# A graph kernel on one core: slots past the last possible pair left out, an empty block dropped in both layers, and a wait of TensorE taken away

## The edit

The number of blocks comes from the 449 possible pairs: NB = 113 in both layers. Block 112 has one slot in the scatters and gathers of GpSimd (its other three slots are still computed), and block 113 is gone from every loop. The tables keep their 456 slots, and the second layer keeps its 19 groups: the conditions of a group go by NG * B = 114. The waits count the DMAs that are issued. TensorE's wait for VectorE's presets on entering the second layer is taken away.

```diff
 def layer0(nc, g, m, a):
-    NB = K // U
+    SLOTS = T + NT - 1
+    NB = -(-SLOTS // U)
...
             for b in range(B):
-                n = len(range(b, blocks, B))
+                n = sum(min(U, SLOTS - j * U) for j in range(b, blocks, B))
                 if n:
-                    engine.wait_ge(row_out[b], 16 * U * n)
+                    engine.wait_ge(row_out[b], 16 * n)
...
-                for u in range(U):
+                for u in range(min(U, SLOTS - j * U)):
                     k = j * U + u
                     pool.indirect_dma_start(
...
-            for b in range(B):
-                pool.wait_ge(row_out[b], 16 * U * len(range(b, NB, B)))
+            scattered(pool, NB)
...
 def attend(nc, g, m, a):
-    NB = K // U
+    SLOTS = g.T + g.NT - 1
+    NB = -(-SLOTS // U)
...
-                for u in range(U):
+                for u in range(min(U, SLOTS - off * U)):
...
-                middle = B <= off < NB + B
+                middle = B <= off < NG * B + B
...
-                if b == 5 and off < NB:
+                if b == 5 and off < NG * B:
...
-                    dve.wait_ge(xl_in[k], (i + (off - 1) // RING + 1) * (16 * U))
+                    dve.wait_ge(xl_in[k], 16 * sum(min(U, SLOTS - q * U) for q in range(k, off, RING)))
...
         def _(pe):
-            pe.wait_ge(preset, 5)
             numbers_of = {}
...
                 if b == 1 and middle:
-                    pe.wait_ge(scored, (grp - 1) * B + B)
+                    pe.wait_ge(scored, min(grp * B, NB))
```

More of the change, by code:

```diff
@@ L1167, in attend @@
     W = P + 2 * H
-    assert NB % B == 0 and K == NG * GS
+    assert K == NG * GS
     with ExitStack() as ctx:
```

## The computation

```python
# layer 0: mean over neighbours, one matmul, residual, layer norm
agg = segment_sum(x[dst], src) / (deg + 1e-6)
x = layernorm(x + relu(concat([x, agg], 1) @ W + b))
# layer 1: attention over edges (4 heads of 32), a further loop at each node
#          whose attributes are the mean of the attributes that come in
s = leaky_relu(x_l[src] + x_r[dst] + e @ W_e)
alpha = softmax over the edges of a node of sum(s * att)
x = layernorm(x + sum of x_l[src] * alpha + bias)
```

## Where the time went without the edit

| | us |
|---|---|
| three timed runs, median | 1480.98 |
| three timed runs, lowest and highest | 1479.98, 1482.34 |
| the profiled execution | 1481.07 |
| its span, first to last instruction | 1479.0 |
| first layer: the fifth part's first load leaves | 656.97 |
| second layer, from ScalarE's first one-hot to the last addition | 803.4 to 1440.0 |
| mean granted TensorE clock, share of full speed | 0.933 |

### One profiled run, no edit

One profiled execution on the slowest core, in us unless ns is written; L12 is line 12 of the kernel. 1 busy time (PEld: TensorE's weight loads), 2 busy tenths in 40 slices (PEclk: granted clock), 3 DMA queues, 4 the chain that ended last, 5 costly groups with the idle time before them and its releaser, 6 DMA issues. The chain is left out here.

```text
span 1479.0 us, 33421 instructions
## 1 busy us (share of the span) xinstructions
PE 1158.1 (78%) x8811; PEld 1040.1 (70%) x8811; DVE 1017.9 (69%) x2386; ACT 835.1 (56%) x2266; POOL 951.6 (64%) x947
## 2 busy tenths in 40 slices
PE   5876768878878878867897888887887888888860
PEld 3866757867877877856665787877777787777740
DVE  6342246656655675656646888888988888898866
ACT  4765535544544546627345865666666666666515
POOL 1777777776775767760007577777777777777504
PEclk9998879999999999989998999999999999999985
DMA  3433255544554545635111333333333333333101
GB/s 98 119 110 94 84 161 162 163 144 143 165 153 124 164 143 176 190 105 141 43 49 50 108 100 91 100 104 93 100 99 100 99 99 99 96 97 101 42 1 43
DMA packets 177449, 160.97 MB, mean 109 GB/s; under 512 B 23342, under 2 KB 145034, under 8 KB 177272
## 3 DMA queue, kind: packets, MB, share of 16 engines
q1 hardware_dynamic: 148088, 100.83, 23.7%
q0 software_dynamic: 29184, 58.01, 13.1%
HBM read 127.11 MB, written 34.39 MB: 109 GB/s over the span
## 5 line engine op out<-in xcount | busy, mean ns | idle before, releaser
L400 POOL DMA_INDIRECT sorted_rows<-row,place_idx x456 | 463.1, 1016 | 192.4 <-issue 167.2
L1259 POOL DMA_INDIRECT xl<-xl_rows,src_idx x436 | 445.7, 1022 | 149.0 <-issue 130.2
L485 ACT COPY row<-ps_x 125x512 f32<-125x512 f32 x114 | 66.7, 585 | 261.4 <-PE ps_x L877 235.0
L1538 PE MATMUL ps_cs<-w_e,attr_t 128*125 128x128 f32 x912 | 186.6, 288 | 0.6 <-issue 0.6
L1539 PE MATMUL ps_cs<-src_sum,onehot_ct 128*125 x912 | 185.9, 288 | 0.0
L680 DVE SCALAR_TENSOR_TENSOR onehot_s<-column,pair_bucket,row_in 128x128 f32<-128x128 f32 x488 | 138.6, 345 | 27.5 <-DMA row_in<-sorted_rows 16.0
L877 PE MATMUL ps_x<-x_nodes,onehot_t 128*125 x912 | 131.2, 290 | 29.4 <-issue 29.3
L1538 PEld LDWEIGHTS ps_cs<-w_e,attr_t 128*125 128x125 f32 x912 | 148.0, 203 | 0.8 <-issue 0.8
L877 PEld LDWEIGHTS ps_x<-x_nodes,onehot_t 128*125 128x125 f32 x912 | 117.2, 198 | 44.6 <-issue 44.3
L1272 ACT ACTIVATE apart<-column,dst_lo 125x128 f32<-125x128 f32 x456 | 145.4, 394 | 5.2 <-PEq L965 5.2
L1539 PEld LDWEIGHTS ps_cs<-src_sum,onehot_ct 128*125 128x125 f32 x912 | 147.1, 203 | 0.0
(11 more groups left out here) (333 smaller groups left out, 2305.6 us busy)
## 6 DMA issues: line engine op xcount, KB each, us to landing
row_in<-sorted_rows SPq DMA_DIRECT2D x135, 264.0 KB
attr<-in_ea SPq DMA_DIRECT2D x456, 62.5 KB
attr_c<-in_ea SPq DMA_DIRECT2D x456, 62.5 KB
sorted_rows<-row,place_idx POOLq DMA_INDIRECT x456
xl<-xl_rows,src_idx POOLq DMA_INDIRECT x456, 3.3
xl_rows<-x_nodes SPq DMA_DIRECT2D x5, 320.0 KB, 2.5
out<-x SPq DMA_DIRECT2D x4, 320.0 KB
sorted_rows<-x SPq DMA_DIRECT2D x5, 66.0 KB, 2.0
```

The costliest lines, as they stand in the source:

```text
L400: pool.indirect_dma_start(out=m.sorted_rows.rearrange("p k w -> (p k) w"), out_offset=bass.IndirectOffsetOnAxis(ap=m.place_idx[:, k:k + 1] ...
L1259: pool.indirect_dma_start(out=xl[off % RING][:, u, :], out_offset=None, in_=m.xl_rows, in_offset=bass.IndirectOffsetOnAxis(ap=m.src_idx[:, ...
L1538: pe.matmul(out, attr_t[off % 2][:, u, :], m.w_e[:], start=True, stop=False)
```

## On the chip

New time over old: 0.9935, so faster.

| | before | after |
|---|---|---|
| median us (8 runs each) | 1480.49 | 1469.16 |
| lowest to highest | 1468.24 to 1482.34 | 1462.58 to 1475.26 |
| profiled execution, and its span | 1481.07, 1479.0 | 1469.52, 1467.7 |
| mean granted clock | 0.933 | 0.938 |

The changed kernel takes 0.9935 of the time of before [0.9914, 0.9956], by the ratio 9.6 us less (6.5 to 12.7). The medians and the two profiled executions both lie 11.3 us apart. The forecast was 8.7 us, 1472.3. The direction and the order of size are right; the table by stages shows which terms carried it, and that part of the 11.3 us is luck of single executions.

The account below looks back on a forecast made before the run. Limits differ by stage: GpSimd's scatters at the first layer's end, VectorE and the group chain in attention. Terms 3.8 + 1.7 + 3.2 = 8.7 us, from 1481.07 to 1472.4 (1472.3 against the median); range 1469 to 1477.

Parts of the forecast that it names:

- Part 1: First layer: three scatters fewer before the fifth part's first load, so it and all behind it come 3.8 us sooner.
- rival B: First layer: the clock holds over TensorE's shorter pause, 1.3 us more gain, 1471.0 us; chance 0.10.
- same slow start: First layer's fifth part: after TensorE's 6.0 us pause the clock falls and returns as before, no gain and no loss.
- Part 2: Start of attention: without TensorE's wait for the presets, turns and VectorE's first use come sooner, 1.7 us (1.25 to 2.15).
- Part 3: End of attention: block 113's work and one message block go, 0.9 + 2.3 = 3.2 us, bounds 2.1 to 4.
- The first piece: Step before attention's last group: VectorE drops block 113's four operations, 0.9 us sooner at the scans.
- The block step: Attention's last group: five message blocks instead of six, one block taking 2.31 us on the path.
- the fill steps: End of attention: filling matmuls come one step earlier; a clock fall one step sooner would cost 1.1 us in all.
- rival D: Attention's groups fall out of their better pattern, 1.4 us per group; 12 more groups give 1489 us; chance 0.11.

Follow-up runs that it names:

- l0_scatters_only: Kernel before with only the seven scatters past slot 448 left out in the first layer, block 113 still computed; 1476.31 us, ratio 0.9978.
- l0_block_only: Kernel before with block 113 gone from the first layer, but all four slots of block 112 still scattered; 1480.66 us, ratio 1.0018.
- only_layer0: Kernel before with the first layer's edits alone: slots end at 449, block 113 gone; 1477.12 us, ratio 0.9995.
- after_again: The changed kernel run once more, unaltered, twelve runs; 1470.51 us, ratio 0.9948 to the kernel before.
- fills_late: keep_clock without the 24 matmuls on zeros in the first layer; 1471.72 us, ratio 0.9951 to the kernel before.
- keep_clock: Changed kernel with matmuls on zeros in TensorE's pauses (first layer, middle stage's end, attention's start and last group); 1462.81 us, ratio 0.9901 to the kernel before.
- fills_early4: fills_late with four blocks of attention gathered early instead of five, and 24 fills instead of 30 at the middle stage's end; 1467.26 us, ratio 0.9928.
- only_preset: Kernel before with only TensorE's wait for VectorE's presets taken away; 1475.48 us, ratio 0.9989.
- only_layer1: Kernel before with the second layer's slot edits alone, TensorE's wait for the presets kept; 1476.77 us, ratio 0.9987.
- early4: Changed kernel with four blocks of attention gathered ahead in the middle stage instead of five; 1468.10 us, ratio 0.9936 to the kernel before.
- keep113: Changed kernel with block 113 still computed in the first layer, only its scatters and block 112's three left out; 1468.44 us, ratio 0.9950.

## Afterwards

### Why the prediction was right, and where its sizes were off

**Part 1, forecast 3.8, measured 3.6 to 3.7 (2.2 to 3.1 in three profiles).** The mechanism is shown by l0_scatters_only against l0_block_only. Off the 3.86 us of three scatters go 0.2 to 0.3 us, as the load leaves 2.98 to 3.08 us after the scatter that is now the last, where it left 2.80 after the empty one. The step had this delay as a possibility and kept 3.8. By the Trainium skill (DMA: Bandwidth & Descriptors, Anatomy of one DMA — SWDGE (gpsimd) path) the full slot would land an estimated 0.15 us later, a term of 3.7; only_layer0's 3.68 and l0_scatters_only's 3.60 agree. After_again, fills_late and keep_clock have 3.98, 3.58 and 4.47 us from scatter to load instead of 2.98 to 3.08, with the same bytes. Between the scatter's start and the load the DMA queues of these three carry something that those of the other seven without the three scatters don't: a transfer of 16 KB that begins in between and that the profile marks as instructions. Queues of after_again from 649.50 to 653.48 (packets, MB, share):

```profile
q0 software_dynamic: 64, 0.13, 10.3%
q8 instruction: 1, 0.02, 1.5%
```

The pause of TensorE was forecast at 6.0 us and was 5.70, and the clock fell over it: rival B (it holds) did not come about in any profile without fills, not even with 4.65 us in l0_scatters_only. The forecast's "same slow start" was wrong in its size, as the half clock over the work was 3.0 us shorter, and that bought little: 43 us into the part VectorE's additions were 0.4 us ahead. In keep_clock the clock was held over the pause and fell in the dense work instead, so the 1.3 us of that rival were not to be had in this way.

What the prediction had no term for is the rest of the way. I wrote that all behind the load moves by 3.86. It did not: the fifth part was 1.79 us shorter and the stage between the layers 1.38 us longer, and by chance they nearly cancel. The first is the second stretch of half clock that before had and after had not, luck as shown above. Of the second, 0.4 us are GpSimd's twenty gathers (27.42 us from the start of the first to the end of the last before, 27.80 in after; 28.50 in after_again). The rest lies ahead of them, where GpSimd waits for SyncE and SyncE for the last table store to land. That wait before and after (engine, what for: total, times, longest), and what the DMA queues carry from the store's issue to its landing, before (770.59 to 773.20) and after (764.98 to 769.00):

```profile
SPq L965 <- DMA xl_rows<-x_nodes: 2.1, 1, 2.1
...
SPq L965 <- DMA xl_rows<-x_nodes: 3.5, 1, 3.5
...
q1 hardware_dynamic: 656, 0.33, 44.0%
...
q1 hardware_dynamic: 656, 0.33, 28.1%
q8 instruction: 1, 0.02, 2.0%
```

SyncE waited 1.4 us longer for the same store of 320 KB, and a 16 KB load of instructions ran beside it. This goes together in all fourteen profiles: the six that have such a load within the store waited 3.5 to 4.0 us, the eight that haven't waited 2.1. Nor does it look like luck. With block 113 in the first layer the load starts 55.2 to 56.4 us after that layer's end and is over before the store's packets begin, about 59 us after it (six profiles of six). Without block 113 it starts at 58.8 to 60.4 us, beside the store, in six of eight. The other two have fills on TensorE: keep_clock, whose 24 extra matmuls in the first layer nearly make up for block 113's, has it at 56.8, and fills_early4 at 66.3. So it seems that fewer instructions ahead of the store move the load of the next ones into it, and that the 0.9 us ahead of the gathers are a price of the change. No run moved that load alone. That it belongs to TensorE's instructions is suggested by keep_clock and not shown.

**Part 2, forecast 1.7, measured 2.5 to 3.0.** This is the term that was mis-sized, and its upper bound of 2.15 was wrong too. The early work on TensorE did what was said: ScalarE's first attribute copy comes 3.82 us after its first row (forecast about 4, before 6.1). That is exactly 2 x (1.28 + 0.63), which the prediction gave as 3.9, so that by its own rows the bound was 2.28. The bound then took the sums to follow 2.15 us sooner, with 0 to 0.9 off for a clock that comes back late against the work. But the clock came back earlier against it. Before, the half clock stood from 800.7 to 814.3, when VectorE's first addition was 0.8 us away. After, it stood from 794.2 to 807.9, so that it ended 8.3 us after the stage's first row for 10.9 before. It also began earlier against the stage's first row, as TensorE's last work of the stage before ended 7.6 us ahead of that row (799.58 - (800.29 - 8.27)) instead of 5.8 (803.40 - (808.40 - 10.78)). In only_preset that was not so: TensorE's work ended 5.8 us ahead of the first row, as in before, and half clock ended 7.7 us behind the row all the same. In the five profiles that keep the wait and turn late it ended 9.4 to 10.9 us behind, in the five without the wait and without fills 7.3 to 8.3. So it was the earlier turns that brought the full clock sooner, and neither the first layer's edits nor the earlier idle stretch is needed.

The Trainium skill (TensorE: Matmul & The Clock Gate, What's actually happening) says that the throttled state is the default and that activity releases it. From that I had drawn that an early thin start buys no earlier full clock, and weighed the lower end, 1.25. The page's sentence fits what was measured, my conclusion from it does not.

**Part 3, forecast 0.9 + 2.3, measured 0.96 + 3.7 (2.0 in after_again, 2.1 in only_layer1).** The first piece came out as worked out in three profiles of the changed end without fills (after, after_again, early4), but in only_layer1 it was 0.2 and in keep113 -0.5, so it is not certain. The block step is 2.31 to 2.32 us, as forecast. The surplus of 1.4 in after lies in the closing steps: before, the adds behind block 106 came after 5.26, 3.37, 2.54, 2.32, 2.32, 2.49 and 2.31 us, in after after 5.18, 2.44, 2.31, 2.31, 2.32 and 2.32. The clock was low from 1418.5 to 1428.7 before and from 1412 to 1415.4 after, so the half clock fell on more of the sums before. After_again, at half clock for 10.2 us again, has the 3.37 us step again, and one at 3.02; early4 has 16.89 us, as after. So the surplus of 1.4 is luck too: it is there in two profiles and not in two (keep113 has 17.94). I had the fill steps moving the fall earlier as a loss of up to 1.1 us. In after and after_again the clock fell 0.9 us behind the add of block 106, where it had fallen 0.2 us ahead of it, so no loss is seen. With the clock held, the piece was 15.9 to 16.0 us in all four kernels with these fills. Only_preset, which has all its blocks, has 0.8 us less than before there, so this much can come without any edit of the end.

**The middle, and rival D.** From block 0's addition to block 112's it took 589.64 us before and 589.33 after, and 586 to 593 in all but l0_block_only (595.7). Five steps were over 9.3 us in before, five in after and six in after_again; rival D needed six more and did not come about. VectorE's waits and GpSimd's in 830 to 1400 of after, for the earlier trace rows, are as they were:

```profile
POOL xl L1260 <- DVE message L1456: 14.6, 9, 6.1
...
DVE bound L1356 <- ACT score_rows L1309: 23.5, 18, 3.0
```

**The sum.** 11.3 - 8.7 = 2.6 us too little: load -0.4, fifth part +1.8, stage between the layers -1.4, start +0.8, middle +0.3, end +1.5. The range, 1469 to 1477, held the median of 1469.16 just inside its lower edge; my range had no room for a gain in a stage whose code the change leaves alone. Without the two gains that are luck (1.8 and 1.4), the terms are 3.6 (load) - 1.4 (between the layers) + 2.5 (start) + 0.9 + 2.3 (end), an estimate of 8 us from the stage lengths above. It is nearer to 6.5 with the 2.8 us that the stage between the layers lost in after_again. The ratios, 9.6 us (6.5 to 12.7) and 7.7 us in after_again, fit such a sum. That the forecast of 8.7 is so near to them is in part luck: the start was put 0.8 too small, and the loss between the layers at nothing.

### What to carry to other kernels

Ask which instruction a load waits for last, not which engine is busy: three scatters that wrote nothing held back 27 blocks of gathers by 3.6 us, while the whole block of dead work on three engines beside them cost nothing that the time shows. Where parts of a change are worth less than the spread of single executions, cut the span at events that both traces have and compare lengths of stages; the ratio confirms only the sum. Take the second profile of the same kernel before you believe a length: two of the gains here came from where the half clock happened to fall. Where a stage changes whose code you left alone, look at the DMA queues for instruction loads in the stretch that grew. And take TensorE's half clock as a stretch with a beginning and an end of its own that lies across the stages: what an edit is worth near it depends on which work falls into it.

### What the runs showed of the hardware that I had not expected

- SyncE waited 2.1 us for the last 320 KB store of the table in eight of the fourteen profiles and 3.5 to 4.0 in the other six, and these six are those in which a 16 KB load of instructions ran within the store. In the same way the load behind the scatter of slot 448 left 0.5 to 1.5 us late in the three profiles that had an instruction load in between. No run moved such a load by itself, so this rests on the match in all profiles.
- The fifth part took 53.4 to 54.1 us in five profiles and 54.9 to 56.0 in nine, with the same loads and gathers. The long ones have a second 3.4 us of half clock in it, 33 to 46 us after its load.
- GpSimd's scatter of slot 448 starts anywhere between 644.6 and 651.4 us in kernels whose code up to there is the same or differs by block 113 alone, so a part of the 13 us between executions is made before the first edit. The middle of attention, 586 to 596 us, is the other place where the profiles part.
- Matmuls on zeros kept the clock up through a pause of the first layer (full from 653.1 to 663.4 us in keep_clock), and it then fell for 3.4 us in the dense work behind it.
